# Two mixture-of-experts layers around linear attention on one core: the attention stage gets an opening sequence of its own, the routing tables and padding are made a step earlier, rewrites stand elsewhere

### Which function is being tuned?

```python
x = x + 0.5 * ffn(layernorm(x))       # 16 experts, the best 2 of each token, and a shared FFN
x = x + attn(layernorm(x))            # linear attention, 16 heads of 8
x = x + 0.5 * ffn(layernorm(x))       # the same FFN weights again

# ffn(x): logits = x @ gate_w + gate_b; scores = softmax(logits); top 2 of 16
#   y = sum over the 2 experts of weight * ((silu(x@w1+b1) * (x@w3+b3)) @ w2 + b2)
#   z = (silu(x@sw1+sb1) * (x@sw3+sb3)) @ sw2 + sb2          (shared); returns y + z
# attn(x): q, k = elu(x@Wq+bq)+1, elu(x@Wk+bk)+1; v = x@Wv+bv
#   per batch and head: kv = k^T v; out = q kv; returns out @ Wp + bp
```

### What was edited?

Three parts.

1. **The second front's first steps (s = -3 to 0) are replaced by a sequence of their own**, `opening()`, on DVE, ACT, PE and POOL, and step 1 gets an order of its own. Group 0's layer norm is done by halves (chunk 0 alone, then chunk 1); the turning for group 1's attention is done inside group 0's attention, the second layer norm and turning of groups 0 and 1 inside the attention of groups 1 and 2; `residual` takes single chunks. In step 1 `rewrite(0)` stands inside group 2's attention, and `largest`, `indices` and `hot` of group 1 (`choose(1)`) and `rewrite(1)` stand behind it. An Exp on one column at the start of ACT's list comes first.
2. **Tables**: `tables` stands right behind `places(7)` in step 7 of both fronts, not in step 8; in the second front `table` and `tables_out` move to step 7 as well, in the first `tables_out` comes one place earlier in step 8. SP's list is unchanged: it waits for `tab_done`.
3. **Rewrites**: in the second front `rewrite(2(s-1)+1)` moves from ahead of `phi_k(a, 0)` to behind `largest(s)` in steps 2 to 8. In the first front `rewrite(2(s-1))` moves behind `gates(m+1)` and `outs`, `rewrite(2(s-1)+1)` from ahead of `hot(s)` to behind `gates(m+5)`, and POOL sends chunk by chunk in the order first(2g), second(2g-1), first(2g+1), second(2g).

```diff
+        def turn_of(g, h=None):
+
+            return g + 1 if h is None else h
+
+        def tiles_of(h=None):
+
+            return slice(0, GT) if h is None else slice(h * CHUNK, (h + 1) * CHUNK)
...
+                def first(c):
+                    g = c // 2
                     pool.wait_ge(slots, g + 1)
                     pool.wait_ge(weighted, g + 1)
                     pool.wait_ge(xhr, 2 * g + 2)
                     pool.sem_inc(passed, 1)
...
+                    send(c, 0, sent0[c % 4])
+
+                def second_choice(c):
+                    pool.wait_ge(rewrote, c + 1)
+                    pool.sem_inc(passed, 1)
+                    send(c, 1, sent1)
+
+                def scales_a(g, h=None):
+                    pool.wait_ge(var_a, turn_of(g, h) + 1)
                     wait(pool, xhr_a, 2 * (g - 1))
-                    pool.tensor_tensor(rs_a[g % 2][:], ve_a[:], k.nhalf[:], ALU.pow
+                    q = tiles_of(h)
+                    pool.tensor_tensor(rs_a[g % 2][:, q], ve_a[:, q], k.nhalf[:, q], ALU.pow
                                        ).then_inc(rstd_a, 1)
...
                 if n == 0:
                     for g in range(GROUPS):
-                        first(g)
-                        second_choice(g)
+                        first(2 * g)
+                        if g >= 2:
+                            second_choice(2 * g - 1)
+                        first(2 * g + 1)
+                        second_choice(2 * g)
+                        if g in (0, GROUPS - 1):
+                            second_choice(2 * g + 1)
                 else:
-                    for s in range(-3, GROUPS):
-                        if 0 <= s + 1 < GROUPS:
+                    scales_a(0, 0)
+                    scales_a(0, 1)
+                    scales_a(1)
+                    scales(0)
+                    scales_a(2)
+                    scales(1)
+                    scales_a(3)
+                    for s in range(GROUPS):
+                        if 2 <= s + 1 < GROUPS:
                             scales(s + 1)
-                        first(s)
-                        if s + 3 < GROUPS:
+                        first(2 * s)
+                        first(2 * s + 1)
+                        if 3 < s + 3 < GROUPS:
                             scales_a(s + 3)
-                        second_choice(s)
+                        second_choice(2 * s)
+                        second_choice(2 * s + 1)
...
-                def moments_a(g):
-                    dve.wait_ge(x2r, 2 * g + 2)
+                def moments_a(g, h=None):
+                    dve.wait_ge(x2r, 2 * g + (2 if h is None else h + 1))
                     dve.sem_inc(passed, 1)
...
@@ -665,14 +689,13 @@
                         indices(s)
                     gates(m)
                     if s == GROUPS:
-                        tables()
-                    rewrite(2 * (s - 1))
+                        tables_out()
                     gates(m + 1)
                     outs(2 * (s - 1) - 1)
-                    if s == GROUPS:
-                        tables_out()
+                    rewrite(2 * (s - 1))
                     gates(m + 2)
-                    rewrite(2 * (s - 1) + 1)
+                    if s == 1:
+                        rewrite(1)
                     if gating:
                         hot(s)
...
+                    if s == GROUPS - 1:
+                        tables()
                     gates(m + 5)
+                    if s > 1:
+                        rewrite(2 * (s - 1) + 1)
...
+                def features(a):
+                    phi_q(a, 0)
+                    phi_q(a, 1)
+                    shifts(a - 1)
+                    shifts_a(a + 1)
+                    phi_k(a, 0)
+                    phi_k(a, 1)
+
+                def choose(s):
+                    largest(s)
+                    indices(s)
+                    hot(s)
+
+                def opening():
+                    for h in range(2):
+                        residual(h)
+                        moments_a(0, h)
+                        if h == 1:
+                            shifts_a(0, 0)
+                        variances_a(0, h)
+                    residual(2)
+                    shifts_a(0, 1)
+                    residual(3)
+                    moments_a(1)
+                    variances_a(1)
+                    phi_q(0, 0)
+                    phi_q(0, 1)
+                    shifts_a(1)
+                    phi_k(0, 0)
+                    phi_k(0, 1)
+                    residual(4)
+                    phi_k(0, 2)
+                    phi_k(0, 3)
+                    heads_only(0)
+                    residual(5)
+                    moments_a(2)
+                    attended(0, 0)
+                    attended(0, 1)
+                    moments(0)
+                    variances(0)
+                    variances_a(2)
+                    features(1)
+                    residual(6)
+                    phi_k(1, 2)
+                    phi_k(1, 3)
+                    heads_only(1)
+                    residual(7)
+                    attended(1, 0)
+                    attended(1, 1)
+                    moments(1)
+                    variances(1)
+                    choose(0)
+                    moments_a(3)
+                    variances_a(3)
+                    sums(0)
+                    places(0)
+                    low(0)
+                    low(1)
+
...
+                    attending, gating = a < GROUPS, s < GROUPS
+                    if s == 1:
+                        features(a)
+                        rewrite(0)
                         phi_k(a, 2)
                         phi_k(a, 3)
                         heads_only(a)
-                    if gating:
-                        indices(s)
-                    if attending:
                         attended(a, 0)
                         attended(a, 1)
-                    if gating:
-                        hot(s)
+                        choose(s)
+                        rewrite(1)
+                    else:
+                        if attending:
+                            phi_q(a, 0)
+                            phi_q(a, 1)
+                            phi_k(a, 0)
+                            phi_k(a, 1)
+                        if s + 2 < GROUPS:
+                            shifts_a(s + 2)
+                        if gating:
+                            largest(s)
+                        rewrite(2 * (s - 1) + 1)
...
+                        if attending:
+                            phi_k(a, 2)
+                            phi_k(a, 3)
+                            heads_only(a)
+                        if gating:
+                            indices(s)
+                        if attending:
+                            attended(a, 0)
+                            attended(a, 1)
+                        if gating:
+                            hot(s)
...
                     if gating:
                         sums(s)
                         places(s)
+                    if s == GROUPS - 1:
+                        tables()
...
-                        tables_out()
                     if b < GROUPS:
                         moments_a(b)
                     gates(m + 4)
+                    if s == GROUPS - 1:
+                        tables_out()
...
-                    act.wait_ge(nmr_a, c // 2 + 1)
+                    act.wait_ge(nmr_a, c // 2 + 2 if c > 1 else c + 1)
...
+                def features(a, c):
+                    exp_q(a, 0)
+                    exp_q(a, 1)
+                    exp_k(a, 0)
+                    exp_k(a, 1)
+                    (rows_a if a == 0 else rows)(c)
+                    exp_k(a, 2)
+                    exp_k(a, 3)
+                    (rows_a if a == 0 else rows)(c + 1)
+
+                def opening():
+                    act.activation(primed[:], k.minus1[:], ACT.Exp)
+                    for c in range(2):
+                        rows_a(c)
+                        turned_a(c)
+                    features(0, 2)
+                    turned_a(2)
+                    projected(0)
+                    turned_a(3)
+                    features(1, 0)
+                    turned(0)
+                    projected(1)
+                    turned(1)
+                    rows_a(4)
+                    exps(0)
+                    rows_a(5)
+                    turned_a(4)
+                    high(0)
+                    turned_a(5)
+                    high(1)
...
+                    if s == 1:
+                        features(a, 2)
+                        turned(2)
+                        projected(a)
+                        turned(3)
+                    elif attending:
...
+                def attention(a, between=None, c=0):
+                    queries(a, 0)
+                    queries(a, 1)
+                    keys(a, 0)
+                    keys(a, 1)
```

(41 more changed lines are left out.)

90 lines of the change are left out of this document (25 added, 65 removed).

### What does the profiler show before the change?

The page is one execution under the profiler, slowest core; times in us unless marked ns, Lnnn a source line. Parts: engine busy times, 40 slices in busy tenths (PEclk is TensorE's granted clock), DMA queues, the critical chain, the costliest instruction groups (busy, mean ns, idle before and its releaser), DMA issues. The chain is left out here.

```text
span 984.1 us, 20397 instructions
## 1 busy us (share of the span) xinstructions
PE 805.0 (82%) x5348; PEld 716.1 (73%) x5349; DVE 581.4 (59%) x2144; ACT 469.6 (48%) x967; POOL 560.2 (57%) x584
## 2 busy tenths in 40 slices
PE   2899989977999999816788998999874999999910
PEld 2677777767999999804566886787654999999910
DVE  7677775644555555544566776766542555555536
ACT  3355654423555555415455665674312555555500
POOL 1476666752777777721167465754540777776730
PEclk9998997997999999957789999999886999999965
DMA  9921221132333333251022201110112333333349
GB/s 277 145 66 60 71 64 52 45 86 72 101 104 103 104 102 95 83 169 34 25 87 79 71 31 39 36 37 31 41 52 68 99 102 101 106 102 99 94 169 373
DMA packets 83816, 90.45 MB, mean 92 GB/s; under 512 B 20391, under 2 KB 69421, under 8 KB 82733
## 3 DMA queue, kind: packets, MB, share of 16 engines
q1 hardware_dynamic: 64046, 45.41, 17.9%
q0 software_dynamic: 17408, 35.95, 10.9%
q10 hardware_dynamic: 2304, 8.39, 2.1%
HBM read 47.45 MB, written 44.37 MB: 93 GB/s over the span
## 5 line engine op out<-in xcount | busy, mean ns | idle before, releaser
L1252 POOL DMA_INDIRECT ys<-e_y,e_x x288 | 275.8, 958 | 150.8 <-issue 87.4
L346 POOL DMA_INDIRECT xs<-f_xrow,f_slot x256 | 254.1, 993 | 137.9 <-issue 71.7
L1371 PE MATMUL e_py<-w,e_at 97*128 (+1 forms) x1152 | 152.1, 274 | 0.0
L1371 PEld LDWEIGHTS e_py<-w,e_at 97*128 97x128 f32 (+1 forms) x1152 | 139.9, 191 | 0.1
L1276 DVE TENSOR_TENSOR e_a<-e_pu,e_sil 128x352 f32<-128x352 f32 x144 | 75.6, 525 | 97.8 <-ACT e_sil L1302 97.8
L1283 DVE TENSOR_SCALAR e_y<-e_py,e_x 128x128 f32<-128x128 f32 x288 | 87.9, 347 | 57.9 <-PE e_py L1371 57.6
L1034 PEld LDWEIGHTS f_pz<-sw,f_gated 128*128 128x128 f32 (+1 forms) x768 | 102.6, 196 | 16.0 <-DVE f_gated L543 6.4
L1302 ACT ACTIVATE e_sil<-e_pu 128x352 f32<-128x352 f32 x144 | 66.7, 463 | 90.9 <-PE e_pu L1348 90.9
L849 ACT ACTIVATE f_sil<-f_phg,sb 128x512 f32<-128x512 f32 (+1 forms) x96 | 65.3, 684 | 92.2 <-PE f_phg L1020 87.6
L1034 PE MATMUL f_pz<-sw,f_gated 128*128 128x128 f32 (+1 forms) x768 | 104.1, 280 | 4.0 <-DVE xa L553 4.0
L1346 PE MATMUL e_pu<-w13h,e_xth 128*128 x288 | 107.3, 373 | 0.0
(11 more groups left out here) (166 smaller groups left out, 1347.2 us busy)
## 6 DMA issues: line engine op xcount, KB each, us to landing
e_x<-xs SPq DMA_DIRECT2D x288, 65.0 KB
f_yt<-ys SPq DMA_DIRECT2D x16, 512.0 KB, 4.8
c_yt<-ys SPq DMA_DIRECT2D x8, 1024.0 KB, 10.4
ys<-e_y,e_x POOLq DMA_INDIRECT x288, 2.3
xa<-in_attn_x ACTq DMA_DIRECT2D x8, 512.0 KB, 10.4
xs<-f_xrow,f_slot POOLq DMA_INDIRECT x256, 2.4
out<-xa ACTq DMA_DIRECT2D x8, 512.0 KB
f_raw<-in_ffn_w SPq DMA_DIRECT2D x32, 88.0 KB
```

Source lines behind the costliest of these rows:

```text
L346: pool.indirect_dma_start(xs, bass.IndirectOffsetOnAxis(slot[:, q, i:i + 1], 0), xrow[:, i, :], None).then_inc(done, 16)
L1252: pool.indirect_dma_start(ys, bass.IndirectOffsetOnAxis(xin[r][:, t, D:D + 1].bitcast(I32), 0), y[r][:, t, :], None).then_inc(sent[r], 16)
L1371: last = pe.matmul(p_y[r][:, t * D:(t + 1) * D], at[r][0:rows_, q], w2, start=c == 0, stop=c == 1, skip_group_check=True)
```

### How fast was the old version?

| | |
|---|---|
| median of 3 runs | 977.5 us |
| profiled execution | 985.87 us, span 984.1 us |
| first front | 0 to 223 us |
| first experts | 223 to 425 us |
| second front | 425 to 746 us |
| second experts and combine | 746 to 984 us |
| busy share of the span | PE 82%, DVE 59%, POOL 57%, ACT 48% |

### Did it help?

The kernel now needs 3.6% less time.

The changed kernel takes **945.5 us** (median of 4 runs, 944.7 to 946.6) against 980.6 for the kernel before (median of 4): a ratio of 0.964, 95% interval 0.959 to 0.970. On another chip, six more runs gave 0.9636 (0.9602 to 0.9670). 953.4 was predicted, with a range of 941 to 965. The profiled execution took 946.0 us, 39.9 less than the one that the sum was made against; the sum said 26.7.

The account below looks back on a forecast made before the run. Only places where a front leaves PE standing were taken to allow gains. Terms 12.5 + 7 + 6.2 + 1 = 26.7 us off the profiled 985.87 give 959.2; against the 977.5 median 24.1 counts, giving 953.4 us, range 941 to 965.

Parts of the forecast that it names:

- Padding and tables: End of second front: 8.5 us of DVE idle, 2.5 of `tables` queue and 1.5 from `largest` go; 12.5, bounds 6 to 12.5.
- Rewrites in the second front: Steps 2 to 6 of the second front: DVE's waits at rewrites go and steps shorten; 7 us, bounds 2.6 to 10.45.
- Opening: Start of second front: gaps 9.5 and 1.5, halves 1, less 5.8 for step 1's uncovered chain; 6.2 us, bounds 2 to 12.
- the first gap: From the end of group 0's attention to group 1's queries, PE without attention matmuls; all 9.5 us counted as gained.
- "wrong" sign: Sign against the forecast: a DVE wait at a rewrite inside an attention; no size given.
- First front: End of first front: POOL's sends end 2 us behind SP's old end, 3 of 6.8 us rewrite waits gained; +1, bounds -2 to +4.8.
- The 2.6 taken off for a slow profile of before: Part of the steps' 7 us that is not a wait (the clock), left out against the median: 24.1 counted instead of 26.7.
- The port's rule: Rival, opening: DVE additions and POOL half powers exclude each other in SBUF, costing 3.4 us; 957, chance 0.15.
- That the opening returns nothing: Rival, second front's start: engines wait inside the attentions as they did between them, without the 6.2; 960 us, chance 0.15.
- That more comes back than was counted: Rival: step 1's chain is covered (12) and all steps run like step 5 (10.45); 944 us, chance 0.15.
- The padding left the end: Rival claimed the opposite: SP's tables late or copies and sends slow each other, end stays near 745; 964 us, chance 0.05.
- the last rival: Slower: rewrite waits move into the attention and ahead of the FFN's operand in steps 2 to 7; 991 us, chance 0.05.

Follow-up runs that it names:

- rw_second: The kernel before with one line moved: in the second front the odd rewrite stands behind `largest` instead of ahead of `phi_k`; ratio 0.990 to the kernel before.
- tables: The kernel before with its tables alone moved, in both fronts (built in step 7, padded from step 7 or 8); ratio 0.987 to the kernel before.
- no_opening: The changed kernel with groups 0 to 2 opened as before, so tables, rewrites and POOL's order stay changed; ratio 0.9745 to the kernel before.
- rw0_late: The changed kernel with `rewrite(0)` moved behind `heads_only`, out of the middle of group 2's attention; ratio 0.961 to the kernel before.

### Why was the prediction right, and where it was off?

*Padding and tables, 12.5 counted.* 11.8 at the end of the second front and 3.0 in the step before it, of which the rewrite's move is a part (rw_second has 2.1 there by itself); the tables alone gave 11.5. Right, and by the mechanism named: 8.2 of the 8.5 us of idle time at the boundary went (9.69 to 1.53).

*Rewrites in the second front, 7 counted between 2.6 and 10.45.* 10.5, and 10.2 with the one line alone: the upper end. The step that was too careful was the one that priced the clock at 2.6: beyond the waits of 4.4 the steps gained 6.1, and in rw_second PE ran 5.1 less for the same matmuls. The short step was the right measure of the others. One sign given for this part was missed: the wait of 1.67 us in step 3, above the 1 us.

*Opening, 6.2 counted.* 6.6 in the traces, 7.1 against no_opening. The pieces hold one by one, by the rows above and the earlier trace rows, each stage counted from its first MEMSET: group 0's queries come 1.2 earlier (1 counted for the halves), the first gap gives 10.5 (9.5), the second 1.3 (1.5), and from the end of group 2's attention to the first silu there are now 5.8 us (5.8) where there were none. The three attentions themselves make up the rest: 0.9 and 0.2 less for groups 0 and 2, 1.7 more for group 1. Not foreseen in that one were PE's 4.06 us ahead of `values_keys`: DVE does group 0's second layer norm first, and `shifts_a(2)`, ahead of `phi_k(1, 0)`, waits 1.29 for a power that POOL does second. DVE's 4.05 us at `rewrite(0)` in the middle of an attention are the "wrong" sign come true. They hold group 1's slots back by 3.7 (rw0_late), but the kernel before stood 3.42 there as well, so this wait is older than the change.

*First front, 1 counted between -2 and +4.8: 7.1, outside its bounds.* The failed step is "I let 3 of them reach the slots", of rewrite waits. The end was right (2.2 longer, 2 counted). But group 7's slots came 9.3 us earlier, or 8.0 against the mean of before, tables and rw_second, which have the same code there (194.1, 190.7, 193.6). All waits vanished in this trace, and with them the low stretches of the clock, which the bound of 4.8 held nothing for. POOL's order, which the sum took only as a price of four more sends, is needed for it: without it the waits grew.

*The sum* was 26.7 against 39.9 in the profiled executions, and the forecast 7.9 us too slow: of the 13 between the two, 6.1 are the first front's, 3.5 the steps', 2.3 the end's and 1.1 the opening's and the expert stages'. The 2.6 taken off for a slow profile of before seem not to have been needed: 19 runs of it on another chip have a median of 983.8, near the profiled 985.9.

*The rivals.* The port's rule ("SBUF — State Buffer", section "Who interferes with whom", of the Trainium skill) did not show: additions at 0.68 to 0.69 beside powers of 1.64, where it would have the later one stand still. The row that seemed to agree, a send of 3.17 us, was a send and no power; it comes in every trace as the first send behind group 1's slots (3.16 to 3.19), and what makes it long was not looked into. That the opening returns nothing is refuted by no_opening (0.9745 against 0.964). That more comes back than was counted is what happened, through the steps and the first front rather than through the opening. That the measured 945.5 is near this rival's 944 is in part luck: its short steps came true, its covered chain of step 1 did not (5.8 us uncovered), and the first front made up for it. The padding left the end. Of the last rival's waits two are left at 4 and 5 us, at `rewrite(0)` and `rewrite(15)`, where DVE stood before too; in the steps between none is above 1.82 us.

### What carries over to other kernels?

Where one queue waits for another engine's transfer, price not only the wait: compare the step with a like step that has none. Here five steps became 10.2 us shorter for 4.7 us less of such waits: PE stood 5.1 less, and ran 5.1 less, at a higher granted clock. A consumer's place and the producer's order belong together: moving the rewrites alone doubled their waits, and with POOL's order too none was left. After such a change, look for the first and the last step, where a wait has nothing to hide behind, and compare it with the same place before: it may be an old one.

### What did the runs show of the hardware?

PE's granted clock fell oftener where DVE had stood at its rewrites: in 8 of 12 stretches of the first front with the old order of sends (granted clocks of 0.87 to 0.92), in 2 of 30 with the new (0.92 and 0.88). But equal waits of PE inside one step went with 0.90 in one kernel and 1.00 in another, so the step itself does not tell its clock.
